# Scores of two heads on two row tiles, output matmuls four heads at a time, in an attention kernel on 8 cores

## What was changed

The two heads of a pair no longer share 97 rows. Head e = 0 lies on rows 0 to 48 and head e = 1 on rows 64 to 112, each with its own shift row, in both `k_res` and `q_st`. `k_res` holds half as many columns, and nothing in it is zero, so the zeros and the semaphores around them go. A score matmul reads 49 rows of one tile, and the heads alternate inside a pair. The loads of queries are two transfers instead of one. The outputs of a group are issued in one piece, both key tiles, behind the scores of every second pair.

```diff
-SHIFT_ROW = WIN_ROW
-ROWS_ALL = WIN_ROW + 1
+HEAD_ROWS = NJ * HD
+TILE = 64
+SIDES = [e * TILE for e in range(2)]
+SHIFT_ROWS = [first + HEAD_ROWS for first in SIDES]
...
-        k_res = sb("k_res", [ROWS_ALL, SB, H * T], BF16)
+        k_res = sb("k_res", [P, SB, NPAIR * T], BF16)
...
-            sp.dma_start(k_res[SHIFT_ROW:ROWS_ALL, :, :], ones_row[:, 0:SB, :]).then_inc(side_rows, 16)
-            sp.wait_ge(zeros_ready, 1)
-            some = zeros[:, :].unsqueeze(1)
-            for e in range(2):
-
-                sp.dma_start(k_res[e * NJ * HD:(e + 1) * NJ * HD, 2:, :]
-                             .rearrange("r b (c e t) -> r (b c) e t", e=2, t=T)[:, :, 1 - e, :],
-                             some.to_broadcast([WIN_ROW // 2, (SB - 2) * NPAIR, T])).then_inc(later_zeroed, 16)
+            for r in SHIFT_ROWS:
+                sp.dma_start(k_res[r:r + 1, :, :], ones_row[:, 0:SB, 0:NPAIR * T]).then_inc(side_rows, 16)
...
-                sp.dma_start(q_st[0:WIN_ROW, s % QBUF, :].rearrange("r (c t) -> r c t", c=NPAIR),
-                             q_scr[qi].rearrange("(c r) j t -> (r j) c t", c=NPAIR))\
-                  .then_inc(q_loaded[s % QBUF], 16)
+                stacked = q_scr[qi].rearrange("(c r) j t -> (r j) c t", c=NPAIR)
+                for e, first in enumerate(SIDES):
+                    sp.dma_start(q_st[first:first + HEAD_ROWS, s % QBUF, :].rearrange("r (c t) -> r c t", c=NPAIR),
+                                 stacked[e * HEAD_ROWS:(e + 1) * HEAD_ROWS]).then_inc(q_loaded[s % QBUF], 16)
...
-            def zeroed(b):
-                pool.memset(k_res[0:WIN_ROW, b, :].bitcast(F32), 0.0).then_inc(k_zeroed, 1)
...
-            zeroed(0)
-            zeroed(1)
...
-                for e in range(2):
-                    h = 2 * pair + e
-                    for k in range(QT):
+                for k in range(QT):
+                    for e, first in enumerate(SIDES):
+                        rows_e = slice(first, first + HEAD_ROWS + 1)
                         last = mm(sc[:, 2 * (i % 2) + e, k * T:(k + 1) * T],
-                                  k_res[:, b, h * T + k * P:h * T + (k + 1) * P],
-                                  q_st[:, s % QBUF, pair * T:(pair + 1) * T])
+                                  k_res[rows_e, b, pair * T + k * P:pair * T + (k + 1) * P],
+                                  q_st[rows_e, s % QBUF, pair * T:(pair + 1) * T])
                 last.then_inc(sc_full, 1)
...
                 scores(i)
-                if i >= 3:
-                    outputs(i - 3)
+                if i >= QT + 1 and i % QT:
+                    for j in range(i - QT - 1, i - 1):
+                        outputs(j)
                 for task in at[i // NPAIR, i % NPAIR]:
                     do(task)
-            for j in range(pairs - 3, pairs):
+            for j in range(pairs - QT, pairs):
                 outputs(j)
```

More of the change, by code:

```diff
@@ L1537, in straight @@
         mine = [sb(f"mine{i}", [P, QT, D]) for i in (1, 2)]
-        k_res = sb("k_res", [ROWS_ALL, SB, H * T], BF16)
+        k_res = sb("k_res", [P, SB, NPAIR * T], BF16)
         v_res = sb("v_res", [P, SNT, 2, GH * VA])
         v_low = sb("v_low", [P, SNT, 2, GH, 2 * VA])
-        q_st = sb("q_st", [ROWS_ALL, QBUF, NPAIR * T], BF16)
+        q_st = sb("q_st", [P, QBUF, NPAIR * T], BF16)
         o_t = sb("o_t", [P, 2, 2, T])
@@ L1568, in straight @@
         zero = sb("zero", [P, 1])
-        zeros = sb("zeros", [WIN_ROW // 2, T], BF16)
         eps = sb("eps", [P, 1])
@@ L1618, in straight @@
         pe_prep, act_prep, pool_prep = sem("pe_prep"), sem("act_prep"), sem("pool_prep")
-        zeros_ready, scales_ready = (sem(n) for n in ("zeros_ready", "scales_ready"))
+        scales_ready = sem("scales_ready")
         xn_ready, pj_full, pj_copied, ends_set = (
@@ L1628, in straight @@
             sem(n) for n in ("qn_ready", "qt_full", "q_high", "qt_copied", "parts_ready"))
-        k_zeroed, later_zeroed, side_rows, shift_row = (
-            sem(n) for n in ("k_zeroed", "later_zeroed", "side_rows", "shift_row"))
+        side_rows, shift_row = (sem(n) for n in ("side_rows", "shift_row"))
         k_stored = [sem(f"k_stored{i}") for i in range(2)]
@@ L1701, in load_k @@
                 sp.wait_ge(k_stored[b % 2], 16 * len(BANDS) * (b // 2 + 1))
-                if b < 2:
-                    sp.wait_ge(k_zeroed, b + 1)
-                for e in range(2):
[L1706 to L1709, removed]
+                stacked = k_scr[b].rearrange("(c r) j t -> (r j) c t", c=NPAIR)
+                for e, first in enumerate(SIDES):
+                    sp.dma_start(k_res[first:first + HEAD_ROWS, b, :].rearrange("r (c t) -> r c t", c=NPAIR),
+                                 stacked[e * HEAD_ROWS:(e + 1) * HEAD_ROWS]).then_inc(k_loaded[b % 2], 16)
             def store_q(qi):
@@ L1722, in load_q @@
                     sp.wait_ge(sc_full, NPAIR * (s - QBUF + 1))
-                sp.dma_start(q_st[0:WIN_ROW, s % QBUF, :].rearrange("r (c t) -> r c t", c=NPAIR),
-                             q_scr[qi].rearrange("(c r) j t -> (r j) c t", c=NPAIR))\
-                  .then_inc(q_loaded[s % QBUF], 16)
+                stacked = q_scr[qi].rearrange("(c r) j t -> (r j) c t", c=NPAIR)
+                for e, first in enumerate(SIDES):
+                    sp.dma_start(q_st[first:first + HEAD_ROWS, s % QBUF, :].rearrange("r (c t) -> r c t", c=NPAIR),
+                                 stacked[e * HEAD_ROWS:(e + 1) * HEAD_ROWS]).then_inc(q_loaded[s % QBUF], 16)
             sp.wait_ge(shift_made, 1)
-            sp.dma_start(q_st[SHIFT_ROW:ROWS_ALL, :, :].rearrange("r b (c t) -> r (b c) t", t=T),
-                         shift_bf[SHIFT_ROW:ROWS_ALL, :].unsqueeze(1).to_broadcast([1, QBUF * NPAIR, T]))\
-              .then_inc(shift_row, 16)
+            for r in SHIFT_ROWS:
+                sp.dma_start(q_st[r:r + 1, :, :].rearrange("r b (c t) -> r (b c) t", t=T),
+                             shift_bf[r:r + 1, :].unsqueeze(1).to_broadcast([1, QBUF * NPAIR, T]))\
+                  .then_inc(shift_row, 16)
             for b in range(2):
@@ L1754, in _ @@
             dve.memset(zero[:, :], 0.0)
-            dve.memset(zeros[:, :], 0.0).then_inc(zeros_ready, 1)
             dve.memset(dord[:, :, :], 0.0)
@@ L2486, in scores @@
                 if c == 0:
-                    pe.wait_ge(q_loaded[s % QBUF], 16 * (s // QBUF + 1))
+                    pe.wait_ge(q_loaded[s % QBUF], 32 * (s // QBUF + 1))
                     if r == 0:
@@ L2490, in scores @@
                     if s == 0:
[L2491 to L2494, removed]
+                        pe.wait_ge(shift_row, 32)
+                        pe.wait_ge(side_rows, 32)
                 if i >= 2:
```

## What the kernel has to compute

```python
def step(carry, i):                                   # up to 3 times
    qp = qcur @ lq_w.T + lq_b
    kp = k_full @ lk_w.T + lk_b
    vp = v_full @ lv_w.T + lv_b
    sq = _ln(qp, lnc_w) * tscale
    sk = _ln(kp, lnd_w)
    scores = jnp.einsum('bhqd,bhkd->bhqk', sq, sk) * inv_sqrt_e
    probs = jax.nn.softmax(scores, axis=-1)
    out = jnp.einsum('bhqk,bhkd->bhqd', probs, vp)
    qcur_n = qcur + out
...
x = x + s * g
```

## Where the time went without the edit

| what | value |
|---|---|
| time, median of 3 runs | 213.98 us |
| profiled execution, its own time | 214.6 us |
| its span, slowest core (core 5) | 212.9 us |
| spans of the eight cores | 205.3 to 212.9 us |
| granted TensorE clock of core 5, mean | 0.931 |
| TensorE busy | 186.1 us, 87% |
| ScalarE busy | 140.2 us, 66% |
| VectorE busy | 125.7 us, 59% |
| GpSimd busy | 63.3 us, 30% |
| first exponential of scores starts | 48.06 us |
| last exponential of scores starts | 200.07 us |
| TensorE and ScalarE busy in 80 to 100 us | 20.00 and 17.98 us |
| exponential of 128x1024, mean of one | 1023 ns |
| output matmul of 256 columns, f32, mean of one | 384 to 391 ns |

### Its profile

The page is one execution under the profiler, slowest core; times in us unless marked ns, Lnnn a source line. Parts: engine busy times, 40 slices in busy tenths (PEclk is TensorE's granted clock), DMA queues, the critical chain, the costliest instruction groups (busy, mean ns, idle before and its releaser), DMA issues.

```text
span 212.9 us, 4530 instructions; the slowest of 8 cores (205.3 to 212.9 us)
## 1 busy us (share of the span) xinstructions
PE 186.1 (87%) x1684; PEld 92.2 (43%) x1684; DVE 125.7 (59%) x422; ACT 140.2 (66%) x189; POOL 63.3 (30%) x100
## 2 busy tenths in 40 slices
PE   8834991878898999999999999999999999999910
PEld 8733440344343444444445344445454544444410
DVE  4673599974827573676479776465547353442460
ACT  2222123119987988998898677878787688977600
POOL 2930014523653731464056232323232120000000
PEclk9975599559999999999999999999999999999995
DMA  5898864772267767236506922222222204000000
GB/s 139 253 169 134 183 193 123 178 217 82 57 173 220 163 191 175 69 114 170 163 3 178 194 76 74 77 75 77 74 77 74 79 27 120 3 0 3 25 0 14
DMA packets 37245, 23.51 MB, mean 110 GB/s; under 512 B 2302, under 2 KB 36638, under 8 KB 37215
## 3 DMA queue, kind: packets, MB, share of 16 engines
q1 hardware_dynamic: 36784, 22.63, 41.0%
q10 hardware_dynamic: 432, 0.53, 1.1%
HBM read 12.39 MB, written 8.78 MB: 99 GB/s over the span
## 4 chain that ended last, share of the span: by engine, by line
PE 72%; DMA 13%; DVE 6%; ACT 3%; SPq 2%; issue 1%; POOL 1%; DVEq 0%; ACTq 0%
PE f_po L2358 29%; PE f_sc L2358 28%; DMA f_xt<-in_x_t 9%; PE f_px L2358 7%; PE f_px L2440 4%; PE f_px L2397 3%; DMA f_q_st<-f_q_scr 2%; DMA f_q_scr<-f_tp 2%; ACT f_e_sb L2340 2%; DVE f_qk L1856 1%; DVE f_k_rest L1889 1%; SPq L1695 1%; DVE f_v_low L1863 0%; DVE f_v_res L1863 0%; ACT f_tpk L2303 0%
## 5 line engine op out<-in xcount | busy, mean ns | idle before, releaser
L2340 ACT ACTIVATE f_e_sb<-f_sc 128x1024 f32<-128x1024 f32 x120 | 120.7, 1023 | 30.0 <-PE f_sc L2358 26.6
L2358 PE MATMUL f_sc<-f_q_st,f_k_res 97*128 97x256 bf16 x480 | 73.1, 275 | 3.0 <-DVE f_v_low L1863 1.2
L2358 PEld LDWEIGHTS f_sc<-f_q_st,f_k_res 97*128 97x128 bf16 x480 | 40.7, 98 | 42.2 <-issue 26.3
L2358 PE MATMUL f_po<-f_e_sb,f_v_low 128*32 128x256 f32 x480 | 38.1, 391 | 0.0
L2358 PE MATMUL f_po<-f_e_sb,f_v_res 128*16 128x256 f32 x480 | 37.3, 384 | 0.1
L1909 DVE COPY f_o_t<-f_po 128x256 f32<-128x256 f32 x30 | 12.7, 425 | 16.6 <-PE f_po L2358 15.3
L2171 POOL TENSOR_TENSOR f_q_n<-f_qk,f_yy 128x256 f32<-128x256 f32 x7 | 6.0, 860 | 42.7 <-DVE f_yy L1769 42.7
L2177 POOL TENSOR_TENSOR f_tp<-f_q_rest,f_zero 128x256 bf16<-128x256 f32 x15 | 9.5, 634 | 23.5 <-DVE f_q_rest L1988 23.5
L1919 DVE RECIPROCAL f_rden<-f_px 128x32 f32<-128x32 f32 x15 | 5.4, 357 | 18.4 <-PE f_px L2440 18.4
L2358 PEld LDWEIGHTS f_po<-f_e_sb,f_v_low 128*32 128x32 f32 x480 | 9.5, 108 | 12.6 <-issue 12.2
L2358 PEld LDWEIGHTS f_po<-f_e_sb,f_v_res 128*16 128x16 f32 x480 | 7.9, 94 | 13.0 <-issue 12.2
(11 more groups left out here) (162 smaller groups left out, 224.7 us busy)
## 6 DMA issues: line engine op xcount, KB each, us to landing
f_q_st<-f_q_scr SPq DMA_DIRECT2D x15, 384.0 KB, 3.9
f_q_scr<-f_tp SPq DMA_DIRECT2D x15, 192.0 KB, 2.1
f_k_res<-f_k_scr SPq DMA_DIRECT2D x14, 192.0 KB, 3.7
f_k_res<-f_zeros SPq DMA_DIRECT2D x2, 960.0 KB, 20.6
f_q_scr<-f_tp SPq DMA_DIRECT2D x15, 128.0 KB, 1.9
f_k_scr<-f_tpk SPq DMA_DIRECT2D x7, 192.0 KB, 2.2
f_q_scr<-f_tp SPq DMA_DIRECT2D x15, 64.0 KB, 2.1
f_e_sb<-in_x SPq DMA_DIRECT2D x2, 448.0 KB, 12.4
```

Source lines behind the costliest of these rows:

```text
L2340: act.activation(e_sb[:, i % EPAIRS, :].rearrange("p (a x) -> p a x", a=2), sc[:, 2 * (i % 2):2 * (i % 2) + 2, :], ACT.Exp)\
L2358: return pe.matmul(out_, l, r, start=start, stop=stop)
```

## Timing with the edit

New time over old: 0.926, so faster.

The changed kernel takes 197.86 us (median of four runs, 197.09 to 198.30) against 213.32 us before in the same comparison: a ratio of 0.926, 95% interval 0.914 to 0.938. The profiled execution took 197.1 us; its slowest core is again core 5, with a span of 195.3 us. In some executions of any of these kernels the cores of a die show a lower granted clock and the time is some per cent longer; the ratios are taken from executions without this.

What follows compares the result with a forecast made beforehand. The prediction took TensorE to set the pace from about 60 us, with ScalarE capping the gain: 213.98 - 7.5 (loop) - 3 (start) gave about 203.5 us; it predicted 204 us, range 198 to 210.5 us.

Steps and rivals of the forecast that it cites:

- TensorE paces the loop: From about 60 us TensorE is busy without a gap; row tiles cut four score matmuls from 0.54 to about 0.3 us.
- ScalarE caps the gain: In the loop, exponentials back to back take 1.07 us each against 1.10 us between scores, limiting the gain to at most 18.5 us.
- Of ScalarE's 18.5 us of waiting for scores about 11 us would stay: In the loop, some 28 small tasks behind grouped outputs each make ScalarE wait about 0.4 us, leaving 7.5 us gained.
- Without the zeros the start moves up by 3 us: At the start, without 1.9 MB of zeros on the queues, xt lands about 3 us sooner and VectorE moves up with it.
- The counter-case: In the loop, row tiles run in turn, doubled outputs stall ScalarE, half clock enters: about 218 us; slower by over 1%: 0.06.

## Afterwards

### Why the kernel got faster, and where the forecast was right and wrong

The main cause is that the two heads of a pair run on two row tiles at once. A pair's four score matmuls then hold TensorE for 0.32 us instead of 0.54, and two pairs in a row for 0.54 us instead of 0.97. With both heads on one tile and the same 49 rows the slot was 0.54 us again, and the loop from the first to the last exponential took 153.4 us instead of 143.5, read on a core whose granted clock was 1.00 from 60 to 180 us. With the row tiles but the old order of the outputs the kernel took 196.7 us (ratio 0.912, 0.901 to 0.923), no slower than the whole change (197.9 us, 0.926, 0.914 to 0.938). Over the eight cores the change shortened the loop from 155.0 to 142.3 us in the mean and moved its start up by 2.8 us.

The forecast went by four steps.

- **TensorE paces the loop, and row tiles would cut the scores to about 0.3 us a pair.** Right: 0.32 us. The Trainium skill's page "TensorEngine Tiling (Array Packing)", section "Key Properties", says that different tiles run their loads and matmuls in parallel, and the traces agree. The forecast had no term for a change between matmuls on the whole array, on row tiles and on column tiles, and the traces show a price of about 0.10 us for one: scores of 97 rows held TensorE for 0.44 us ahead of a matmul on the whole array and for 0.54 us ahead of outputs on column tiles, and a small task on the whole array took 0.59 us ahead of 49-row scores where it took 0.49 us ahead of 97-row ones. By the same page of the Trainium skill, changing the tiling mode drains the TensorE. What the 0.10 us consists of no run separates. So the row tiles also cost something at every such neighbour; with the outputs grouped, 49 rows on one tile gave a loop of 153.4 us where 97 rows gave 147.1 to 149.4 us.
- **ScalarE caps the gain, at 1.07 us for an exponential back to back, and its own busy time gives nothing.** This step failed. The figure came from three exponentials in 3.22 us, but these were fed by scores that TensorE finished 1.10 us apart. It was TensorE's pace read on ScalarE. When scores are ready, exponentials start about 0.92 us apart, their ends overlapping: two took 1.94 us. The trace of the kernel before had such a pair, just behind two small activations that had let a backlog form:

```profile
134.16 0.23 ACT L2247 ACTIVATE f_yyu<-f_lnu 128x32 f32<-128x32 f32 x1
134.30 1.95 ACT L2340 ACTIVATE f_e_sb<-f_sc 128x1024 f32<-128x1024 f32 x2
```

  The busy time of the 120 exponentials fell from 120.7 to 116.2 us through this, 4.5 us that the sum had at zero. At 0.10 us for each overlap that is some 45 more exponentials that start in the tail of another (an estimate from these two numbers). The Trainium skill's page "ScalarE: Activation LUTs", section "What ACT_TABLE_LOAD costs", says that back-to-back activations overlap by about 93 ns; here it is 1.02 - 0.92 = 0.10 us, so the trace agrees.
- **Of ScalarE's 18.5 us of waiting for scores about 11 us would stay, since the new order makes it wait behind small tasks, and 7.5 us would be gained.** The size came out nearly right, by luck: the idle time before all 120 exponentials fell from 30.0 to 21.1 us, 8.9 us, and the part spent waiting for scores from 26.6 to 20.3 us. The reason was wrong: with the row tiles and the old order of the outputs the idle time was 22.0 us. The waits behind tasks are there in both orders, and the new order returned nothing. Nor do the 11 us come out of the figures given for them: outputs of 1.12 us, scores of 0.6 and a task of 0.66 make 2.38 us against 2.14, a wait of 0.24 us and not 0.4, which for 28 tasks is 6.7 us. Together, 8.9 and 4.5 make 13.4 us of ScalarE's time, of which 11.9 us show in the loop on core 5.
- **Without the zeros the start moves up by 3 us.** Right. With the same bytes sent again to an unused tile the kernel took 201.4 us, 3.4 us over the change by the medians and 2 to 3 us by the ratios. In the mean of the eight cores the first exponential started 3.6 us later with them. The transfer of `xt` landed after 17.3 us on the profiled core and after 14.4 us on the same core of the changed kernel.

The step that failed is therefore the cap: exponentials were taken to start 1.07 us apart at best where 0.92 us was measured, so their busy time stood in the sum at nothing where it fell by 4.5 us, and the loop on core 5 gave 11.9 us where 7.5 were forecast. The start gave about what was forecast.

The counter-case was that the tiles run in turn, that doubled outputs stall ScalarE and that the lower clock enters the loop. The first two did not come about: the slot was 0.32 us, and the grouped outputs alone, without row tiles, gave 207.0 us (ratio 0.965, 0.957 to 0.973). The lower clock did enter, for a short stretch: on core 5 TensorE waited 3.2 us for a load of queries up to 63.1 us, and the granted clock stood at 0.50 from 64 to 66 us, where 16 output matmuls took 1.84 us instead of 0.99. From 80 to 180 us it was 1.00, though TensorE was busy only 91.7 us of these 100.

The two parts of the change are substitutes. Alone the grouping is worth 3.5%, since two pairs take 1.97 us of TensorE instead of 2.20 us. Behind the row tiles it takes another 7 us in 100 off TensorE, and ScalarE stays at 89.3 us busy in 100, as without it.

### What to carry to other kernels

A back-to-back run on a trace is a floor only if its inputs lay ready: compare the spacing with the feeder's period, and take the floor from a place where a backlog had formed. Two heads stacked with zeros on one set of rows can be put on two row tiles at no more matmuls, and the zeros' transfers go as well, which here gave 2 to 3.5 us at the start. When two edits relieve the same engine, expect the second to give little once another engine is nearly full (ScalarE at 89% here). Matmuls on part of the rows pay about 0.10 us here wherever they stand beside one on the whole array, so count these neighbours too.

### What the runs showed of the hardware

Matmuls on the two row tiles overlap also when they are issued as two on one tile, then two on the other: the slot was 0.32 us in either order, and 0.54 us when all four lay on one tile. The cause of this indifference was not tried. Fewer rows gave nothing by themselves: ahead of the outputs 49 rows on one tile took 0.54 us for four matmuls of 256 columns, as 97 rows did.

A change between matmuls on the whole array, on row tiles and on column tiles cost about 0.10 us each time: 0.44 against 0.54 us for the same four 97-row scores, 0.49 against 0.59 us for the same small task.
